# Attention of an image: the tail's block transpose and copy on VectorE, moved ahead of the copy of the second head set

**Trace summary.** How to read it: one execution, slowest core, us unless ns; L and a number is a source line. 1 busy time by engine, 2 the same in 40 slices (tenths; PEclk the granted TensorE clock), 3 DMA queues, 4 the chain that set the end, 5 groups by cost and what they waited for, 6 DMA issues and landing times.

```text
span 2210.6 us, 68183 instructions
## 1 busy us (share of the span) xinstructions
PE 1958.9 (89%) x19314; PEld 1689.2 (76%) x19314; DVE 1392.0 (63%) x6228; ACT 1353.4 (61%) x4719; POOL 1443.6 (65%) x2220
## 2 busy tenths in 40 slices
PE   4988998999999999999968787876999999999985
PEld 4777776777777777777757666665999999999984
DVE  5777426777777777777754545453666666666655
ACT  3545326888888787888855555553555555555541
POOL 6777436777777777777746677776565656656554
PEclk7999879999999999999988999998999999999999
DMA  8899699960000000000011111111222222222249
GB/s 182 171 178 175 148 422 419 421 207 0 0 0 0 0 0 0 0 0 0 0 56 43 46 53 51 49 50 50 64 67 69 67 67 69 67 67 69 68 140 325
DMA packets 159489, 213.40 MB, mean 97 GB/s; under 512 B 28400, under 2 KB 128556, under 8 KB 149804
## 3 DMA queue, kind: packets, MB, share of 16 engines
q1 hardware_dynamic: 140166, 172.54, 26.5%
q0 software_dynamic: 18944, 38.60, 5.4%
q10 hardware_dynamic: 320, 1.54, 0.3%
HBM read 91.62 MB, written 120.98 MB: 96 GB/s over the span
## 4 chain that ended last, share of the span: by engine, by line
PE 58%; DVE 25%; issue 7%; DMA 3%; POOL 2%; ACT 2%; DVEq 1%; SPq 0%; POOLq 0%; ACTq 0%
PE bank L1593 12%; PE bank L1612 12%; PE bank L581 6%; DVE work L1077 5%; DVE region L1077 4%; PE bank L877 4%; PE bank L866 4%; PE bank L1307 3%; DVE region L1091 3%; PE bank L813 3%; PE bank L1317 3%; PE bank L803 2%; PE bank L859 2%; ACT xT L1358 2%; DMA xT<-routed_rows 2%
## 5 line engine op out<-in xcount | busy, mean ns | idle before, releaser
L1672 POOL DMA_INDIRECT routed_rows<-xT x300 | 350.8, 1169 | 245.2 <-DVE xT L1659 156.6
L1622 ACT ACTIVATE xT<-bank,xT 128x128 f32<-128x128 f32 x1200 | 343.2, 369 | 256.5 <-PE bank L1593 256.5
L1539 POOL DMA_INDIRECT slot_rows<-xT,work x284 | 275.8, 971 | 133.9 <-issue 81.3
L1635 DVE COPY xT<-region 128x1028 f32 x302 | 213.7, 708 | 222.1 <-issue 202.9
L1593 PE MATMUL bank<-xT 128*128 128x128 f32 x2408 | 333.3, 282 | 0.0
L1612 PE MATMUL bank<-xT 128*128 128x128 f32 x2400 | 317.8, 275 | 0.0
L1593 PEld LDWEIGHTS bank<-xT 128*128 128x128 f32 x2408 | 293.4, 192 | 9.5
L1612 PEld LDWEIGHTS bank<-xT 128*128 128x128 f32 x2400 | 292.9, 192 | 0.0
L954 POOL TENSOR_SCALAR work<-work 128x128 f32<-128x128 f32 x528 | 186.5, 382 | 85.5 <-DVE work L1083 85.5
L954 POOL TENSOR_SCALAR region<-region,work 128x128 f32<-128x128 f32 x512 | 180.9, 382 | 78.2 <-DVE work L1083 78.2
L1016 ACT ACTIVATE work<-work 128x128 f32<-128x128 f32 x528 | 204.4, 393 | 16.1 <-DVE work L1077 16.1
(11 more groups left out here) (261 smaller groups left out, 4306.3 us busy)
## 6 DMA issues: line engine op xcount, KB each, us to landing
slot_rows<-region SPq DMA_DIRECT2D x73, 1040.0 KB, 23.4
region<-in_x_dram SPq DMA_DIRECT2D x192, 196.0 KB
xT<-slot_rows SPq DMA_DIRECT2D x302, 65.0 KB
xT<-routed_rows SPq DMA_DIRECT2D x17, 1024.0 KB, 7.4
region<-in_L_ffn_re_w_dram SPq DMA_DIRECT2D x32, 256.0 KB, 5.8
routed_rows<-xT POOLq DMA_INDIRECT x300
slot_rows<-xT,work POOLq DMA_INDIRECT x284, 2.3
out_dram<-xT SPq DMA_DIRECT2D x17, 256.0 KB, 4.9
```

Of the source, the lines that this page charges most:

```text
L1539: nc.gpsimd.indirect_dma_start(slot_rows, bass.IndirectOffsetOnAxis(ap=send_to[q][:, j, k:k + 1], axis=0), send[q][:, j, k, :], None).then ...
L1622: nc.scalar.activation(act_r[u % 2][:, k, :], bank[2 + u % 2][:, k * 128:(k + 1) * 128], ACT.Gelu, bias=tile_w[u % 3][:, 2 * HIDDEN + k:2 ...
L1635: nc.vector.tensor_copy(tile_w[c % 3].unsqueeze(1), expert_w[:, bass.ds(e, 1), :]).then_inc(w_ready, 1)
L1672: nc.gpsimd.indirect_dma_start(routed_rows, bass.IndirectOffsetOnAxis(ap=y_to[u], axis=0), y_row[u], None).then_inc(y_sent[u], 16)
```

**Old kernel.**

| what | value |
|---|---|
| median of 3 runs | 2216.81 us (2206.25 to 2229.76) |
| profiled execution: its time, its span | 2212.43 us, 2210.6 us |
| granted TensorE clock, mean of the span | 0.959 |
| busy share of the span: PE, DVE, ACT, POOL | 89%, 63%, 61%, 65% |
| window 800 to 900 us (attention), busy us of 100: PE, DVE, ACT, POOL | 92.41, 74.37, 81.91, 73.14 |
| granted TensorE clock in that window | 1.00 |
| distance between two images in the chain of waits (DVE transpose at 720.28, 732.42, 744.57, 756.71 us) | 12.14 us |
| idle of the PE weight loads at L866, released by DVE L1114, 700 to 1000 us | 37.3 us in 25 images |
| idle of the PE matmuls at L866, released by DVE L1114, 700 to 1000 us | 16.6 us in 25 images |

**Computes.**

```python
h = h + attn(layernorm(h), ...)      # x: 64 x 142 x 128, f32

def attn(x, Wl, bl, Wq, Wk, Wv, Wo, bo):
    xh = einsum('bsi,hoi->bhso', x, Wl) + bl[None, :, None, :]
    Q, K, V = (einsum('bhsi,hid->bhsd', xh, W) for W in (Wq, Wk, Wv))
    scores = einsum('bhsd,bhtd->bhst', Q, K)
    scores = where(causal, -inf, scores)
    A = softmax(scores, axis=-1)
    F = einsum('bhst,bhtd->bhsd', A, V)
    cat = transpose(F, (0, 2, 1, 3)).reshape(b, s, h * hd)
    return cat @ Wo.T + bo
```

**Change tried.** VectorE's work for an image holds the same instructions in another order. Before: copy of set 1, tail copy (L1111), a wait for that copy, block transpose (L1114). After: block transpose, tail copy, copy of set 1. VectorE now waits on the normalised tail itself before the block transpose. TensorE waits for the block transpose and also for the tail copy before `f_tail_fill`, since the block transpose no longer comes behind the tail copy.

```diff
@@ attn_pe, image @@
                 v_fill(pe, w)
                 pe.wait_ge(tb_ev, at(i, u, 1, 1))
+                pe.wait_ge(tt_ev, at(i, u, 1, 1))
                 f_tail_fill()
@@ attn_dve, image @@
                     t_evac(0)
                 inverse(0)
                 if not head:
-                    t_evac(1)
+                    dve.wait_ge(normt_done, at(i, u, 4, 4))
+                    nc.vector.transpose(probsT_t[:, :, MAIN:MAIN + BLOCK], probs_t[:, :, MAIN:MAIN + BLOCK]).then_inc(tb_ev, 1)
                     dve.wait_ge(tt_mm, at(i, u, 1, 1))
                     nc.vector.tensor_copy(probsT[:, :, :, MAIN:SEQ],
                                           bank[5][:, :].rearrange("p (r j s) -> p r j s", r=SETS, j=OWN)[:, :, :, 0:TAIL]).then_inc(tt_ev, 1)
-                    dve.wait_ge(tt_ev, at(i, u, 1, 1))
-                    nc.vector.transpose(probsT_t[:, :, MAIN:MAIN + BLOCK], probs_t[:, :, MAIN:MAIN + BLOCK]).then_inc(tb_ev, 1)
+                    t_evac(1)
                 inverse(1)
```

**Estimate beforehand.** It took VectorE and TensorE to bound the attention stage in turn; removing the copy of set 1 from their handover saves 0.58 us in each of 64 images, 37 us: 2216.8 - 37 = 2180 us, range 2166 to 2198.

**After the run.** New time over old: 0.9857, so faster.

| | before | changed |
|---|---|---|
| median of 4 runs each | 2214.89 us (2206.25 to 2229.76) | 2182.78 us (2177.76 to 2189.49) |
| ratio, 95% interval | | 0.9857 (0.9825 to 0.9889) |
| profiled execution: its time, its span | 2212.43 us, 2210.6 us | 2178.01 us, 2175.8 us |
| granted TensorE clock, mean of the span | 0.959 | 0.959 |
| distance between two images in the steady stretch | 12.14 us | 11.46 us |

A forecast was written before the change was run, and what follows sets the result against it.

The forecast's parts named there:

- What bounds the stage: Attention stage: the end waits in turn for VectorE and TensorE, image after image, every 12.14 us.
- The ceiling: Tail product: 0.58 us is nearly all TensorE can win, as its V product ends at 804.98; idle 0.67 us.
- The size per image: Handover to TensorE: without the copy of set 1, the tail product starts near 805.06 instead of 805.65, 0.58 us earlier.
- The sum: Attention stage: 0.58 us in each of 64 images, 37 us, giving 2180 us; later stages untouched.
- ScalarE and GpSimd: Tail scores move from 808.38 to about 807.8, ScalarE's copy in time; either engine binding by 0.2 us loses 13 us.
- The clock: Attention stage: TensorE about 97% busy; a clock of 0.88 adds 47 us, giving 2227 us; slower by over 1%: 0.02.

**Why the prediction was right, and which of its terms was off.**

**The cause.** The kernel became faster, from 2214.89 to 2182.78 us, because one 0.66 us copy on VectorE, that of the second head set (set 1), no longer stands between the score maxima and TensorE's tail product. TensorE idled 0.66 us an image there before and does not idle now; the interval from image to image went from 12.14 to 11.46 us. With this copy alone moved behind the tail's work, and nothing else of the change, the interval was 11.59 us and the time 0.9889 of before; with the copy left in front and only the tail's two instructions exchanged it was 12.06 us and the time did not differ clearly from before (0.9984, interval 0.9955 to 1.0013).

**What bounds the stage.** The prediction said that VectorE and TensorE carry the chain in turn, and that the tail product waits for VectorE although its own V product is finished. Right: the chain of the changed kernel goes from the V product straight into the tail product, without TensorE standing idle.

**The ceiling.** It said that TensorE can win little more than the 0.67 us until its V product ends. Right: with the tail's work done another 0.7 us earlier on VectorE the interval stayed at 11.46 us.

**The size per image, the term that was off.** The prediction took 0.58 us an image: VectorE starts the tail's work where the chain of waits has the copy of set 1 (804.38 us), needs 0.32 us for the block transpose, 0.31 for the tail copy and 0.05 for the signal, one after the other, and TensorE starts then (its own terms give 0.59). It measured 0.68. Counted from the start of the V product, the prediction has the tail product at 1.10 us (0.42 + 0.63 + 0.05), the changed kernel at 1.03, when the V product is done too; in the kernel before it was 1.69. All three terms were off:

- VectorE begins 0.33 us after the start of the V product, not 0.42. The timeline of the kernel before has its copy of set 1 at 804.29; the chain of waits counts it only from the end of the instruction in front, 804.38.
- VectorE needed 0.55 us for the two, not 0.63: with no wait between them the second started 0.20 us after the first. With the old wait between the two they took 0.71 us, the tail product started at 1.09 us, and 0.13 us of the 0.68 us were missing.
- TensorE starts 0.15 us after the end of the tail copy (705.48, 705.63), not 0.05. The 0.05 came from a handover that ended with the block transpose, where it was 0.06.

The Trainium skill, "VectorE: DVE Perf Modes", section "The DRAIN you can't avoid", has a measurement of eight copies in which a semaphore after each cost nothing extra, and says that a next instruction that is not held starts earlier; the 0.20 us here bear out the second, while for this pair the first was not seen (0.71 us with the wait and in the other order, 0.55 without).

**The sum.** The prediction multiplied by 64 and had 37 us and 2180 us; measured were 32 us and 2182.78 us, well inside 2166 to 2198. That it came so close is luck: a gain per image that was taken too small and losses elsewhere that had no term cancel. The 60 steady images gave 40.3 us, but the second to fourth image of the profiled execution took 5.7 us more than before and the part behind the attention 2.7 us more. Neither is shown to belong to the change: the same program run again passed those first images in 35.86 us instead of 42.73, and was at 2172.10 us in the median, and the unchanged part behind the attention varied by 15 us over six profiles. The stretch ahead of the first block transpose, nearly all of it unchanged, varied by 12 us (343.75 to 355.27). The prediction had no term for this scatter, which is large enough for one sample of the change to show 32 us and the other 45.

**ScalarE and GpSimd.** It said that the tail scores move with the tail product, since ScalarE's copy of the V tail keeps up, and that GpSimd might come to bind by 0.2 us. ScalarE: right, 2.71 us from the tail product to the tail scores after, 2.73 before. GpSimd does not bind: its wait before the next tail's normalisation went from 0.78 us an image to almost nothing, but it still waits 2.47 us for VectorE's first reciprocal. In the changed kernel run again every second interval was 11.53 us in place of 11.46, and the trace speaks against GpSimd there too. In a long interval (from 706.69 us) TensorE's matmuls for the main scores start 4.80 us after the block transpose, in the short one behind it (from 718.22 us) 4.70; only later, at 7.3 us, comes GpSimd's normalisation, and in the long interval it waits 0.21 us for VectorE. What makes these intervals longer is open.

**The clock.** The strongest way to a slower kernel was a clock that gives way when TensorE is 97% busy; the prediction priced it at 0.88, the clock of the kernel before between 300 and 400 us, and held it unlikely. Right to do so: TensorE was 97% busy, and the granted clock was 1.00 throughout the steady stretch, its upper level, 2.4 GHz. The Trainium skill, "TensorE: Matmul & The Clock Gate", section "Part 1: The HAM clock gate", has it the same way round: the default is the lower level and activity lifts it. The 0.88 was moreover not the clock of the images: it averages 0.74 from 300 to 340 us, mostly work ahead of the attention, and 1.00 from 352 us on. In the changed kernel the clock fell to 0.50, the lower level of 1.2 GHz, twice within the first images, each time behind a stall of TensorE of some 3 us; where the same kernel had no stall it stayed at 1.00 from 352 us on. In five of six profiles TensorE stood still there, for 1.7 to 5.4 us at a time with no releaser, in that of the kernel before once (1.7 us, with the clock at 1.00 behind it). What causes these stalls is open. They came while the DMA engines were busy all the time (420 GB/s), in the first output projection and in the first matmuls of the loop. The Trainium skill, "Runtime: NRT & Kernel Launch", section "Instruction fetch mechanics", says that a taken branch beyond the two loaded pages makes the engine wait for a fetch by DMA; no run here shows that this is what happened.

**What to carry to other kernels.**

Where one engine hands over to another, look at what it does in between that the next consumer doesn't need yet: moved behind the handover, the same work cost nothing here, since its own consumer came later. The gain is capped by what the waiting engine has to do itself, which the timeline shows as the gap between the end of its last own instruction and its next start (here 0.67 us, and 0.68 came). Read a start from the timeline rather than from the chain of waits, which counts an overlapping instruction only from the end of the one in front (0.09 us here). An order of two VectorE instructions that needs no wait between them took 0.08 us less here than their durations add up to; and a gain of 1 to 2% should be read from the interval of the loop in the trace, since unchanged parts of this program scatter by some 10 us.

**What the runs showed of the hardware that was not expected.**

- Two VectorE instructions with no wait between them overlapped: a block transpose of 0.28 us and a copy from PSUM of 0.35 us were done in 0.55 us, and 0.20 us lay between their starts. With a wait on a semaphore between them (in the other order) the starts lay 0.40 us apart and the two took 0.71 us.
- From VectorE to TensorE the handover took 0.15 us from the end of the tail copy to the first matmul (705.48 to 705.63 in the changed kernel, 711.79 to 711.94 with only the tail's two instructions exchanged), and 0.06 us from the end of the block transpose (805.59 to 805.65 in the kernel before, 704.60 to 704.66 with only the copy of set 1 moved).
- In the first images of the attention the granted clock was 0.87 over 17 us in one profile and 1.00 in another profile of the same program, and only the first had stalls of TensorE there; the three images took 42.73 and 35.86 us. Behind each of the two stalls of 3.0 and 2.8 us the clock fell to 0.50; behind one of 1.7 us in the kernel before it stayed at 1.00.
